# GpSimd's scatter and gathers written out from resident row numbers, and one 24-column product for an edge tile's destination values

### What does this kernel compute?

```python
for l in range(L):                                   # 3 layers, 16 relations, 4 heads
    ht = jnp.einsum('nd,rdo->nro', h, W_rel[l])
    msg = ht[src, etype]
    h_rel = jax.ops.segment_sum(msg, dst, num_segments=n)
    h_rel = h_rel + h @ W_loop[l] + b_rel[l]
    z = (h @ W_gat[l]).reshape(n, H, DH)
    el = jnp.sum(z * attn_l[l], axis=-1)
    er = jnp.sum(z * attn_r[l], axis=-1)
    e = jax.nn.leaky_relu(el[src] + er[dst], 0.2)
    m = jax.ops.segment_max(e, dst, num_segments=n)
    ex = jnp.exp(e - m[dst])
    denom = jax.ops.segment_sum(ex, dst, num_segments=n)
    alpha = ex / denom[dst]
    h_gat = jax.ops.segment_sum(alpha[:, :, None] * z[src], dst, num_segments=n)
    ...
```

### What does the change do?

GpSimd's staging copies are gone: the indirect DMAs take their row numbers straight from `slot` and `rel_row`, and the scattered records straight from `rec`. Its two loops are written out, so every address is a constant, and the waits on its own copies are gone; a gather now waits only for its ring buffer. On TensorE the three products of 8 columns an edge tile, summed in PSUM, become one product of 24 columns; VectorE sums the three parts into a new tile `er_top_here` by one reduce, frees the PSUM bank there, and takes its two operands from the new tile.

```diff
@@ gpsimd, scatter
-            def stage_put(i, k):
-                cols = bass.ds(i * (2 * G) + k * G, G)
-                nc.gpsimd.tensor_copy(index[k][0:EP, :], slot[:, cols]).then_inc(index_staged, 1)
-                nc.gpsimd.tensor_copy(put_rec[k][0:EP, :, :], rec[:, cols, :]).then_inc(index_staged, 1)
-                pool.wait_ge(index_staged, staged.add(2))
-                passed()
-                for g in range(G):
+            for group in range(RANKS):
+                k = group % 2
+                pool.wait_ge(slots_ready, group + 1)
+                if group >= 2:
+
+                    pool.wait_ge(put_done[k], group // 2 * (16 * G))
+                for c in range(group * G, (group + 1) * G):
                     nc.gpsimd.indirect_dma_start(
-                        out=records, out_offset=bass.IndirectOffsetOnAxis(ap=index[k][0:EP, g:g + 1], axis=0),
-                        in_=put_rec[k][0:EP, g, :], in_offset=None).then_inc(put_done[k], 16)
+                        out=records, out_offset=bass.IndirectOffsetOnAxis(ap=slot[:, c:c + 1], axis=0),
+                        in_=rec[:, c, :], in_offset=None).then_inc(put_done[k], 16)
@@ gpsimd, gathers
-                def gather_round(i, first):
-                    for j in range(RING):
...
-                            pool.wait_ge(gathered[ahead], i * (16 * G) + (before_p + (j + 1) // RING) * 16 * G)
-                            passed()
-                        stage_index(i * RING + (j + 1), ahead)
-
-                        pool.wait_ge(group_done[j], i + (before_p + 1))
-                        passed()
-                        pool.wait_ge(index_staged, here)
-                        passed()
...
+                for group in range(ROUNDS * RING):
+                    j = group % RING
+                    pool.wait_ge(group_done[j], before_p + group // RING + 1)
+                    for g in range(G):
+                        t = group * G + g
+                        nc.gpsimd.indirect_dma_start(
+                            out=ring[j][:, g, 0:width], out_offset=None, in_=table,
+                            in_offset=bass.IndirectOffsetOnAxis(ap=rows_of[:, t:t + 1], axis=0)).then_inc(gathered[j], 16)
@@ tensor, edge_terms
-                            for n in range(3):
-                                last = nc.tensor.matmul(er_top_ps[k][:, g, :], member[k][:, g, :],
-                                                        er_top_flat[:, bass.ds(columns[g] + n * 2 * HEADS, 2 * HEADS)],
-                                                        start=n == 0, stop=n == 2)
+                            last = nc.tensor.matmul(er_top_ps[k][:, g, :], member[k][:, g, :],
+                                                    er_top_flat[:, bass.ds(columns[g], 6 * HEADS)], start=True, stop=True)
@@ vector, scores
-                    link(v.tensor_tensor(e, edge_el[:, bass.ds((i * RING + j) * G, G), :], er_top_ps[k][:, :, 0:HEADS], ALU.add))
+                    link(v.tensor_reduce(er_top_here[:, :, :], er_top_ps[k].rearrange("p g (n c) -> p g c n", n=3), AX.X, ALU.add))
+                    tell(er_top_taken[k])
+                    link(v.tensor_tensor(e, edge_el[:, bass.ds((i * RING + j) * G, G), :], er_top_here[:, :, 0:HEADS], ALU.add))
                     link(v.scalar_tensor_tensor(e, e, 0.2, e, ALU.mult, ALU.max))
-                    link(v.tensor_tensor(e, er_top_ps[k][:, :, HEADS:2 * HEADS], e, ALU.subtract))
-                    tell(er_top_taken[k])
+                    link(v.tensor_tensor(e, er_top_here[:, :, HEADS:2 * HEADS], e, ALU.subtract))
                     tell(score_ready[k])
```

More of the change, by code:

```diff
@@ L140, in gnn_stack @@
         HALF_RING = RING // 2 * G * (D + ZW)
-        index = [sb(f"index{j}", [P, G], u32) for j in range(RING)]
         onehot_all = sb("onehot", [P, 2, G, P])
@@ L149, in gnn_stack @@
         score = [sb(f"score{k}", [P, G, HEADS]) for k in range(2)]
+        er_top_here = sb("er_top_here", [P, G, 2 * HEADS])
         el_table = sb("el_table", [P, SPLITS, HEADS * NT], bf16)
@@ L217, in gnn_stack @@
         grouped = high_f[:, 4 * TILES:8 * TILES].rearrange("p (c f) -> p c f", f=4)
-        put_rec = [sb(f"put_rec{k}", [P, G, 4]) for k in range(2)]
         KEYS_IN_RING = 256
@@ L300, in gnn_stack @@
         sums3 = sums.rearrange("p (b d) -> p b d", d=D)
-        er_top_ps = [ps[:, 3072 + 512 * k:3072 + 512 * k + 2 * G * HEADS]
-                     .rearrange("p (g c) -> p g c", c=2 * HEADS) for k in range(2)]
+        er_top_ps = [ps[:, 3072 + 512 * k:3072 + 512 * k + 6 * G * HEADS]
+                     .rearrange("p (g c) -> p g c", c=6 * HEADS) for k in range(2)]
         msg_ps = [ps[:, 512 * k:512 * k + D + ZW] for k in range(MSG_SLOTS)]
@@ L339, in gnn_stack @@
         slots_ready = sem("slots_ready")
-        put_staged = sem("put_staged")
         put_done = pair("put_done")
@@ L352, in gnn_stack @@
         group_done = [sem(f"group_done{j}") for j in range(RING)]
-        index_staged = sem("index_staged")
         onehot_ready = pair("onehot_ready")
@@ L395, in gnn_stack @@
         z_added = sem("z_added")
-        pool_passed = sem("pool_passed")
         sums_made, sums_turned, sums_back = sem("sums_made"), sem("sums_turned"), sem("sums_back")
@@ L617, in _ @@
         def _(pool):
-            def passed():
-                nc.gpsimd.sem_inc(pool_passed, 1)
             nc.gpsimd.iota(lane[:, :], [[1, P]], base=0, channel_multiplier=0, allow_small_or_imprecise_dtypes=True)
@@ L637, in _ @@
             pool.wait_ge(blank_stored, 16)
-            staged = Steps(index_staged)
-            def stage_put(i, k):
-                cols = bass.ds(i * (2 * G) + k * G, G)
-                nc.gpsimd.tensor_copy(index[k][0:EP, :], slot[:, cols]).then_inc(index_staged, 1)
-                nc.gpsimd.tensor_copy(put_rec[k][0:EP, :, :], rec[:, cols, :]).then_inc(index_staged, 1)
-                pool.wait_ge(index_staged, staged.add(2))
-                passed()
-                for g in range(G):
-                    nc.gpsimd.indirect_dma_start(
-                        out=records, out_offset=bass.IndirectOffsetOnAxis(ap=index[k][0:EP, g:g + 1], axis=0),
-                        in_=put_rec[k][0:EP, g, :], in_offset=None).then_inc(put_done[k], 16)
[L651 to L659, removed]
-                    passed()
-                    pool.wait_ge(put_done[k], i * (16 * G))
-                    passed()
-                    stage_put(i, k)
-            staged.now = staged_first * DEG_ITERS
+            for group in range(RANKS):
[4 more added lines that the diff above has]
+                for c in range(group * G, (group + 1) * G):
+                    nc.gpsimd.indirect_dma_start(
+                        out=records, out_offset=bass.IndirectOffsetOnAxis(ap=slot[:, c:c + 1], axis=0),
+                        in_=rec[:, c, :], in_offset=None).then_inc(put_done[k], 16)
             pool.wait_ge(item_done, ITEMS)
@@ L673, in _ @@
                 table, rows_of, width = relation_rows, rel_row, ROW
-                def stage_index(group, j):
-                    nc.gpsimd.tensor_copy(index[j][:, :], rows_of[:, bass.ds(group * G, G)]).then_inc(index_staged, 1)
-                    return staged.add()
-                def gather_round(i, first):
-                    for j in range(RING):
-                        ahead = (j + 1) % RING
-                        here = staged.now
-                        if before_p or not first or ahead == 0:
-                            pool.wait_ge(gathered[ahead], i * (16 * G) + (before_p + (j + 1) // RING) * 16 * G)
-                            passed()
-                        stage_index(i * RING + (j + 1), ahead)
-                        pool.wait_ge(group_done[j], i + (before_p + 1))
-                        passed()
-                        pool.wait_ge(index_staged, here)
[L692 to L696, removed]
@@ L698, in _ @@
                 for k in HALVES:
                     pool.wait_ge(rel_stored[k], 16 * TABLE_ROUNDS * (before_m // ROUNDS))
[L700 to L712, removed]
@@ L713, in _ @@
-                staged.now = base + RING * ROUNDS
+                for group in range(ROUNDS * RING):
[6 more added lines that the diff above has]
+                            in_offset=bass.IndirectOffsetOnAxis(ap=rows_of[:, t:t + 1], axis=0)).then_inc(gathered[j], 16)
@@ L1878, in _ @@
                 messages(0, 0)
-                for i in steps.rounds(dve_, ROUNDS - 1, RING * 4):
+                for i in steps.rounds(dve_, ROUNDS - 1, RING * 5):
                     sums_round(i, False)
```

### What did one profiled run look like?

How to read it: one execution, slowest core, us unless ns; L and a number is a source line. 1 busy time by engine, 2 the same in 40 slices (tenths; PEclk the granted TensorE clock), 3 DMA queues, 4 the chain that set the end, 5 groups by cost and what they waited for, 6 DMA issues and landing times. The chain is left out here.

```text
span 5143.1 us, 80447 instructions
## 1 busy us (share of the span) xinstructions
PE 3631.0 (71%) x22704; PEld 2390.6 (46%) x22705; DVE 2975.2 (58%) x4931; ACT 1551.2 (30%) x3116; POOL 1860.5 (36%) x1920
## 2 busy tenths in 40 slices
PE   6996115888888588777666658677666866666796
PEld 5664114555555344444444445454445444444343
DVE  7777976777778623456555546655555655554202
ACT  0110001456610122244344425344443534333000
POOL 4777881000000000000777720177770047774000
PEclk9999987999999799889787789877878978777898
DMA  2000001455555498569444429844444954443684
GB/s 57 3 3 3 2 10 38 118 144 155 160 181 179 145 320 287 199 251 381 131 123 127 125 38 358 316 123 126 125 120 147 380 201 125 126 127 72 234 263 153
DMA packets 374630, 793.97 MB, mean 154 GB/s; under 512 B 57810, under 2 KB 224560, under 8 KB 359473
## 3 DMA queue, kind: packets, MB, share of 16 engines
q1 hardware_dynamic: 279281, 585.75, 33.1%
q0 software_dynamic: 72704, 164.92, 13.1%
q10 hardware_dynamic: 22464, 40.90, 2.1%
HBM read 501.27 MB, written 289.67 MB: 154 GB/s over the span
## 5 line engine op out<-in xcount | busy, mean ns | idle before, releaser
L1253 PE MATMUL ps<-ring,onehot 128*128 128x260 f32 x2496 | 1060.7, 554 | 528.1 <-DVEq L1276 523.7
L694 POOL DMA_INDIRECT ring<-relation_rows,index x1248 | 1248.4, 1000 | 387.9 <-issue 337.1
L1859 DVE TENSOR_TENSOR agg<-agg,ps 128x260 f32 x1248 | 530.9, 425 | 571.5 <-PE ps L1253 411.3
L676 POOL COPY index<-rel_row 128x8 uint32 (+1 forms) x159 | 32.0, 201 | 2248.6 <-DMA relation_rows<-ring 1651.3
L1253 PEld LDWEIGHTS ps<-ring,onehot 128*128 128x128 f32 x2496 | 502.7, 248 | 554.9 <-issue 542.5
L647 POOL DMA_INDIRECT records<-put_rec,index x400 | 548.4, 1371 | 152.6 <-issue 107.7
L868 ACT ACTIVATE onehot<-lane,minus_local 128x128 f32<-128x128 f32 x1248 | 381.5, 388 | 673.1 <-DVEq L1276 672.7
L1229 PEld LDWEIGHTS ps<-er_top,member 128*128 128x128 bf16 x3744 | 337.8, 113 | 351.1 <-issue 196.9
L1109 PE MATMUL ps<-ring,hT 128*128 128x512 f32 (+1 forms) x1010 | 426.8, 573 | 76.0 <-DVEq L1276 76.0
L1060 PE MATMUL ps<-ring,onehot 128*128 128x256 f32 x1392 | 348.4, 396 | 74.8 <-issue 39.6
L1229 PE MATMUL ps<-er_top,member 128*128 x3744 | 310.5, 175 | 50.9 <-DVEq L1276 46.5
(11 more groups left out here) (356 smaller groups left out, 5361.1 us busy)
## 6 DMA issues: line engine op xcount, KB each, us to landing
relation_rows<-ring SPq DMA_DIRECT2D x78, 2048.0 KB, 7.8
adjacency<-agg SPq DMA_DIRECT2D x600, 128.0 KB, 1.9
ring<-adjacency SPq DMA_DIRECT2D x90, 832.0 KB, 4.7
ring<-adjacency SPq DMA_DIRECT2D x90, 768.0 KB, 4.9
member<-source_d SPq DMA_DIRECT2D x156, 256.0 KB, 3.7
onehot<-scatter_d SPq DMA_DIRECT2D x39, 1024.0 KB, 9.3
member<-member_d SPq DMA_DIRECT2D x156, 256.0 KB
agg<-adjacency SPq DMA_DIRECT2D x35, 832.0 KB, 4.9
```

The costliest lines, as they stand in the source:

```text
L694: nc.gpsimd.indirect_dma_start(out=ring[j][:, g, 0:width], out_offset=None, in_=table, in_offset=bass.IndirectOffsetOnAxis(ap=index[j][:, ...
L1253: nc.tensor.matmul(slot_ps, onehot[k][:, g, :], ring[j][:, g, :], start=True, stop=True).then_inc(z_sum, 1)
L1859: v.tensor_tensor(at, at, msg_ps[g % MSG_SLOTS], ALU.add).then_inc(z_added, 1)
```

### How long did it take before?

| what | before |
|---|---|
| median time | 5138.78 us |
| profiled execution: time, span | 5144.98 us, 5143.1 us |
| TensorE (PE) matmul | 3631.0 us busy, 71% |
| VectorE (DVE) | 2975.2 us busy, 58% |
| GpSimd (POOL) | 1860.5 us busy, 36% |
| gathers, L694 | 1248.4 us busy in 1248 |
| scatters, L647 | 548.4 us busy in 400 |
| sum products, L1253 | 1060.7 us busy in 2496 |
| destination lookups, L1229 | 310.5 us busy in 3744 |

### What was expected?

GpSimd was taken to set the pace in the scatter and the sums passes. From 5139 us, 41 for the scatter and 10 net for the three passes came off, giving 5088 us, range 5062 to 5118.

### What happened to the run time?

Change in run time: -1.3%.

The changed kernel takes 5073.6 us (median, 5071.27 to 5080.12) against 5140.42 us before (four runs each; 5138.78 was the median of the first three): a ratio of 0.9869, 95% interval 0.9851 to 0.9887, which is 58 to 77 us saved and 67 in the middle. The spans of the two profiled executions, 5143.1 and 5069.7 us, differ by 73.4 us.

A forecast was written before the change was run, and what follows sets the result against it.

The forecast's parts named there:

- GpSimd paces the scatter, and VectorE waits for it: In the scatter GpSimd sets the pace; VectorE idles 45.0 us for the records, so up to 45 us saved shorten the kernel.
- 41 us for the scatter: Scatter: 0.95 us lost between groups, 47 us over 50 groups, counted as 41 us because some six groups absorb the gap.
- The six groups set aside: Scatter: some six groups run while VectorE's work slows each DMA to 2.2 us; there the gap looked absorbed already.
- The lookups are off the path inside a pass: Sums passes: GpSimd's gathers set the pace while TensorE idles, so the 207 us of lookups leaving TensorE are off the path.
- 5 us a pass from a quicker start: Start of each sums pass: a quicker pipeline start may shorten the 10.05 us wait for the first ring buffer by 5 us.
- 13 us for the index copies of the gathers: Sums passes: the index copy costs about 0.09 us a group beyond the normal gap, 13 us over 156 groups.
- VectorE's reduce and two operands now in SBUF may delay gathers by some 0.1 us a group: Sums passes: a delay of some 0.1 us a group to gathers, taking back most of the index copies' 13 us.
- The way to a slower time: 1648 written-out indirect DMAs: gaps widen from 0.30 to 0.40 us, costing 165 us, ending near 5250 us; slower given chance 0.05.

### Why was the prediction right, and where it was off?

The forecast was 5088 us, a gain of 51; 5073.6 were measured, a gain of 67. Of the 16 us between them some 5 lie in the scatter and 10 to 12 in the passes, both on the same side. Within the passes one miss made up for part of another: the index copies were put 5 us too high, and a delay of 16 us did not come.

**GpSimd paces the scatter, and VectorE waits for it: right.** This is the main cause of the measured outcome. Before, VectorE stood idle 45.0 us until the sorted records came back; with the scatter's copies and waits taken out, it does not wait at all. That part alone took the time to 0.9908 of before, 47 us of the 67. What mattered was the wait: GpSimd copied a group's row numbers and records, 0.2 us each, and then stood 0.91 us, after the end that the trace shows for the second copy, before the first DMA that waits for both. With the same copies made one group ahead, the stretch between groups fell from 1.25 to 0.53 us and VectorE's wait to 15.4 us.

**41 us for the scatter: a little low.** The stretches between GpSimd's groups of eight scatter DMAs were counted at 0.95 us of loss each, from one of 1.25 us less the usual gap of 0.30, and six groups were set aside, because VectorE's work slows their DMAs. The mean stretch was longer: the 49 of them were 71.6 us in sum, 1.46 each, as some copies beside VectorE's work took up to 2.51 us. They fell to 14.9 us (49 of 0.30), and the DMAs became 5 us longer in sum, so with a start 0.8 us earlier the scatter ended 52.6 us earlier. Only 46.1 of these reached VectorE's next step, for its 45.0 us of slack was the limit (VectorE's own work before it ended 1.1 us earlier). Between kernels with the old scatter and with the new, the first gather starts 45 us earlier on average (2448.9 against 2403.5 us).

The six groups set aside gained next to nothing. Timeline of the kernel after, where VectorE runs one-hot compares back to back:

```profile
498.71 1.23 DVE L1337 TENSOR_TENSOR onehot<-hT,lane 125x1024 bf16<-125x1024 f32 x1
498.79 2.20 POOL L638 DMA_INDIRECT records<-gat  x1 [0.30 <-issue]
...
499.85 1.22 DVE L1338 TENSOR_TENSOR onehot<-hT,lane 125x1024 bf16<-125x1024 f32 x1
...
501.21 1.23 DVE L1337 TENSOR_TENSOR onehot<-hT,lane 125x1024 bf16<-125x1024 f32 x1
...
501.30 2.20 POOL L638 DMA_INDIRECT records<-gat  x1 [0.30 <-issue]
```

Here a scatter DMA takes 2.20 us instead of 1.19, and one starts every 2.51 us, the time of two of VectorE's compares. The DMA at 498.79 ends 1.05 us after the compare that it began beside (499.94). The copies between groups fitted into that beat: from one group's start to the next it was 20.1 to 20.3 us with the copies and is 20.1 without them, in five of these six groups. By the Trainium skill, page "SBUF — State Buffer", section "SBUF: two separate sides", a VectorE operation with two SBUF inputs and a GpSimd operation that reads SBUF exclude each other from a shared port pair for a whole instruction; the trace agrees on GpSimd's side, at 2.20 against 1.19 us, while the compares keep their 1.22 us. In the kernel before, too, a scatter DMA beside a VectorE instruction of two inputs and 3.49 us (705.24) took 4.27 us and ended 1.07 us after it, and beside a reduce of one input and 3.49 us (701.47) the DMAs kept 1.19 to 1.20. No run changed VectorE's work, so the port as the cause is argued and not shown.

**The lookups are off the path inside a pass: right, but 207 us was the wrong size.** It was taken for granted that two thirds of the products take two thirds of their 310.5 us with them. The busy time fell only to 245.3 us. Between two sum products the three products of 8 columns took 0.22 or 0.27 us from first to last, and the one of 24 takes 0.18 or 0.23. Nothing hung on it, since GpSimd's gathers set the pace. Only at the start of a pass, where the lookups stand on the path, did their number count: three groups of 3.1 to 3.3 us became three of 1.0.

**5 us a pass from a quicker start: right.** With the lookups alone changed, GpSimd's waits for the first of its four ring buffers to be used up fell from 29.2 to 14.8 us over the three passes, and the kernel gained 12 us (5 to 19); in the whole change they are 16.1 us.

**13 us for the index copies of the gathers: too high.** With the gathers alone written out, the gaps between gathers fell by 8 us in sum (385 to 377) and the time of the kernel by 8 us (0.5 to 15). Those copies were already made a group ahead, and so cost 0.05 us a group instead of 0.09.

**"VectorE's reduce and two operands now in SBUF may delay gathers by some 0.1 us a group": this step failed.** It took about 16 us (156 groups) off the forecast gain. No delay is seen: a gather takes 993 ns on average in the changed kernel, 1000 before, and kernels with the old lookups lie between 994 and 1001. The three passes were forecast to give 10 us (the terms themselves, 13 + 15 - 16, give 12); the shorter starts and the shorter gaps give 14 + 8 = 22 by the traces of the parts, and 12 + 8 = 20 by their times.

The measured parts add up: the ratios of the kernels with the scatter, the gathers and the lookups changed alone (0.9908, 0.9985 and 0.9976) multiply to 0.9869, the ratio of the whole change.

**The way to a slower time, that fetching the written-out DMAs widens each gap: it did not happen.** The gap between two DMAs stays 0.30 us, and with only the loops written out and the copies kept the time was 0.9999 of before.

### What carries over to other kernels?

When an engine copies something small and waits for it, look at the wait and not at the copy: a pair of copies of 0.4 us in all cost 0.95 us a group beyond the usual gap, 0.23 once they were made a group ahead, and nothing once the DMA took its row numbers and data from where they lay. Then look for who stands idle at the end of the chain, for that idle time (45 us here) is the most that the repair can bring. And work taken from an engine off the path counts only where that engine is on it: at the starts of the three passes, not in the groups behind them.

### What did the runs show of the hardware that was not expected?

- Three products of 8 columns with the same 0/1 matrix, between two sum products, took 0.22 or 0.27 us from first to last; one of 24 took 0.18 or 0.23. In a row at a pass start, at a granted clock of 0.50 (the level of 1.2 GHz), 24 products took 3.1 to 3.3 us and 8 took 1.0, as many times less as there are fewer of them.
- Indirect DMAs kept a gap of 0.30 us in a loop and written out, with row numbers from a staged copy and from a wide resident tile.
- GpSimd's copies, too, are held up by VectorE: the copy of a group's row numbers, 0.20 us as a rule, took 1.80 and 2.51 us before the change, at 699.67 and 721.53 us, where VectorE worked on tiles of 3200 columns for 1.8 to 3.5 us each; each copy ended within 0.05 us of VectorE's instruction.
